# Adapter and LoRA kernel on one core: x of a pair in one load, four raw batches, six batches turned in blocks

## The chip, the cores and the metric

The kernel runs on one core of a Trainium2 chip. The metric is device time in microseconds (us), the median of some runs. Beside the runs there is one execution taken by the hardware profiler, whose span (first to last instruction) is what the rows below are counted in.

## The reference

For each of 8 batches of 128 x 512 values, an adapter (one of 16 matrices of 512 x 512) is picked by an id, and y = x w^T. Then a routed LoRA layer works on y:

```python
w = weight[adapter_ids]
y = einsum('bij,bkj->bik', x, w)
q = y[:, 107:127, :].mean(axis=1)
routing = softmax(q @ router_W.T + router_b)          # 8 experts of rank 16
base = y @ W.T + b
t = einsum('bsd,erd->bser', y, A)
lora = einsum('bser,eor,be->bso', t, B, routing) * 2.0
return x + base + lora
```

All of it is float32.

## The kernel before

x, the adapters and the weights come from HBM with the contraction in the 128 partitions, x and an adapter in four chunks of 128. The batches are worked on in four pairs (PAIRS = 4; g is the pair, b the batch). For each batch TensorE makes y = x w^T with 512 columns (y_raw, L475, or y_split, L484) into a PSUM bank. y then has to be turned, so that its 512 features lie in the partitions. From the turned y of both batches of a pair come t (project_t, L513), four output chunks of the base layer (base, L517), and behind the softmax over the experts the LoRA part of each chunk (lora, L522); VectorE adds bias and x (finish, L413) and SyncE stores the pair.

Precision: a raw product takes float32 operands in two passes; a split one has each operand as a high and a low part in a faster type, and takes three products (hi x hi, hi x lo, lo x hi) for each chunk. ScalarE makes the high part (hi_x, hi_wc, hi_yT, hi_az, hi_b) and VectorE the rest by a subtraction (lo_x and so on). Batches 0 to RAW - 1 = 2 are raw, the others are split. y, t and the weights of the second layer are always split.

Turning: for batches below ON_PE = 4 ScalarE copies y to SBUF (copy_y, L258), TensorE transposes it in four products (transpose_y, L497), and hi_yT and lo_yT read the result in PSUM. For the others VectorE transposes in blocks of 32 x 32 (turn, L377 and 378) into y_turn, and four DMAs of 64 KB (move_blocks, L210) carry the blocks to their partitions in yT_raw:

```python
def move_blocks(b):
    sp.wait_ge(y_turned, b - ON_PE + 1)
    for n in range(NT):
        sp.dma_start(yT_raw[b % 2][:, n]..., y_turn[b % 2][n * T:(n + 1) * T]...)
            .then_inc(yT_in[b - ON_PE], 16)
```

The order of the work is written out by hand for every engine; semaphores tie the engines together, and an instruction that waits holds all that stand behind it on its engine. SyncE (SP in the rows) issues the loads: wc of batch 0 in three pieces, x of batch 1, wc of batch 1 in halves, then x by pairs, wc by halves, and the weights of the second layer (rest) in three pieces among them; behind all loads come store(0), the moves of batches 4 and 5, store(1), the moves of 6 and 7, store(2) and the last store in four. ScalarE issues one load, x of batch 0, at its start. TensorE begins with WARM_UPS = 10 products on zeros (L537).

In the loop over g (L572) TensorE makes half of y_split(2g+2), project_t(g) and the router's logits(g), the other half, all of y_split(2g+3), and then base and lora of the four chunks. project_t(g) waits for the turned y of both batches of pair g (yT_lo_ready), logits(g) for the router parts of VectorE, lora for tsT_lo.

Of the kernel before, what the change touches and what calls it, by code (L numbers as in the profile page):

```python
# [18 lines left out]
def adapter_lora_kernel(nc, xT, ids, wcT, rest, out):  # L19
# [12 lines left out]
    RAW = 3  # L32
    WARM_UPS = 10
    ON_PE = 4
# [4 lines left out]
    with ExitStack() as ctx:  # L39
# [114 lines left out]
        def x_arrived(b):  # L154
            return x_in[b if b < 2 else b // 2 + 1]

        def wc_arrived(b, c):
            return first_wc_in[min(c, HALF)] if b == 0 else wc_in[b - 1][c // HALF]
# [10 lines left out]
        def _(sp):  # L169
# [4 lines left out]
            def load_wc(b, chunks):  # L174
                sp.dma_start(wc_raw[:, b, chunks, :].rearrange("p c o -> p (c o)"),
                             wcT[bass.ds(a[b], 1), :, chunks, :].rearrange("a p c o -> (a p) (c o)"))\
                    .then_inc(wc_arrived(b, chunks.start), 16)
# [15 lines left out]
            load_wc(2, half_of(0))  # L193
            load_rest(0, slice(0, FIRST))
            load_wc(2, half_of(1))
            load_rest(1, slice(FIRST, SECOND))
            load_rest(2, slice(SECOND, THIRD))
            load_wc(3, half_of(0))
            load_wc(3, half_of(1))
            for g in range(2, PAIRS):  # L200
                load_x(g)
                for b in (2 * g, 2 * g + 1):
                    load_wc(b, half_of(0))
                    load_wc(b, half_of(1))
# [5 lines left out]
            def move_blocks(b):  # L210
                sp.wait_ge(y_turned, b - ON_PE + 1)
                for n in range(NT):
                    sp.dma_start(yT_raw[b % 2][:, n].rearrange("p c s -> p (c s)"),
# [121 lines left out]
        def _(dve):  # L335
# [312 lines left out]
```

## Time and profile before

| | us |
|---|---|
| runs of the kernel before, median of 3 | 76.84 (76.49 to 78.28) |
| the profiled execution, its own time | 75.62 |
| its span | 73.9 |
| TensorE, VectorE, ScalarE busy | 67.7, 42.0, 28.9 |
| all loads and stores | 15.30 MB by DMA, 12.08 MB of it read from HBM |

The profiled execution has 1.7 us outside its span. A TensorE instruction counts as busy to its modelled end, so two in a row overlap; how often the engine takes a new one shows in the starts. "PEld" is the load of the weights of a product, which runs beside the product ahead of it.

### The profile page before, as it was taken

Reading aid. Unit: us, or ns where it says so; the run is one execution under the profiler, and the core shown is the slowest. Engines: PE = TensorE matmul, PEld = TensorE weight load, DVE = VectorE, ACT = ScalarE, POOL = GpSimd, SP = SyncE. Lnnn points to the kernel's source line nnn. Section 1 sums busy time; section 2 is a strip of 40 time slices with the busy share of each in tenths; the row PEclk is TensorE's granted clock in tenths of the full one; section 3 lists DMA queues with packets and bytes.
Section 4 is the critical chain, followed back from the end, with each engine's and each line's share of the span. In section 5 each row is a group of like instructions: output and inputs, shape, how many; then the busy total and the mean of one; then the engine's idle time right before and its main releaser. Section 6 shows DMA issues by size and latency. Waiting matters only on the chain.

```text
span 73.9 us, 1130 instructions
## 1 busy us (share of the span) xinstructions
PE 67.7 (92%) x406; PEld 54.0 (73%) x406; DVE 42.0 (57%) x102; ACT 28.9 (39%) x59; POOL 1.2 (2%) x10
## 2 busy tenths in 40 slices
PE   3994999999999999999959999999999999999930
PEld 1322334535699998999648999989789999999920
DVE  1000000046988999979984898799832379241620
ACT  3400003239668998359059990301500330240000
POOL 6000000000000000000000000000000000000000
PEclk9999999999999999999999999999999999999999
DMA  0458899999999999998700443006014420420142
GB/s 0 142 152 284 299 418 421 398 417 419 404 417 404 406 408 406 413 406 319 293 13 13 100 108 71 0 0 284 4 40 93 96 59 0 195 98 0 53 160 71
DMA packets 6918, 15.30 MB, mean 207 GB/s; under 512 B 768, under 2 KB 3328, under 8 KB 6912
## 3 DMA queue, kind: packets, MB, share of 16 engines
q1 hardware_dynamic: 6768, 14.97, 54.5%
q10 hardware_dynamic: 144, 0.26, 1.0%
q8 instruction: 3, 0.05, 0.3%
q14 instruction: 3, 0.02, 0.1%
HBM read 12.08 MB, written 2.10 MB: 192 GB/s over the span
## 4 chain that ended last, share of the span: by engine, by line
PE 86%; DMA 5%; SPq 3%; issue 2%; DVE 1%
PE ps_o L509 31%; PE ps_y L480 12%; PE ps_o L526 8%; PE ps_t L509 8%; DMA wc_raw<-in_wcT_dram 5%; PE ps_o L480 5%; PE ps_y L491 4%; PE ps_y L493 4%; PE ps_y L492 4%; PE ps_yT L491 3%; SPq L170 3%; PE ps_yT L493 2%; PE ps_yT L492 2%; PE ps_yT L502 2%; PE ps_l L532 1%
## 5 line engine op out<-in xcount | busy, mean ns | idle before, releaser
L509 PE MATMUL ps_o<-yT_hi,az_hi 128*128 128x256 f32 x64 | 18.1, 283 | 0.0
L509 PE MATMUL ps_o<-yT_lo,az_hi 128*128 128x256 f32 x64 | 17.9, 279 | 0.0
L509 PE MATMUL ps_o<-yT_hi,az_lo 128*128 128x256 f32 x64 | 17.9, 279 | 0.0
L509 PEld LDWEIGHTS ps_o<-yT_hi,az_hi 128*128 128x128 f32 x64 | 12.0, 188 | 0.1
L509 PEld LDWEIGHTS ps_o<-yT_hi,az_lo 128*128 128x128 f32 x64 | 12.0, 188 | 0.1
L509 PEld LDWEIGHTS ps_o<-yT_lo,az_hi 128*128 128x128 f32 x64 | 12.0, 188 | 0.0
L357 DVE TENSOR_TENSOR wc_lo<-wc_raw,wc_hi 128x1024 fp32r<-128x1024 f32 x10 | 11.8, 1217 | 0.0
L364 DVE TENSOR_TENSOR yT_lo<-ps_yT,yT_hi 128x512 fp32r<-128x512 f32 x4 | 2.8, 688 | 14.2 <-ACT yT_hi L266 14.2
L415 DVE SCALAR_TENSOR_TENSOR o_sb<-ps_o,rest_raw,xT_raw 128x256 f32<-128x256 f32 x16 | 7.2, 477 | 6.0 <-PE ps_o L526 6.0
L480 PE MATMUL ps_y<-wc_raw,xT_raw 128*128 128x512 f32 x16 | 9.1, 712 | 1.0 <-DMA wc_raw<-in_wcT_dram 1.0
L279 ACT CAST wc_hi<-wc_raw 128x1024 fp32r<-128x1024 f32 x10 | 10.0, 1056 | 0.0
L480 PEld LDWEIGHTS ps_y<-wc_raw,xT_raw 128*128 128x128 f32 x16 | 3.4, 229 | 6.0 <-issue 4.2
L285 ACT ACTIVATE expd<-logit,nmax 128x8 f32<-128x8 f32 x8 | 2.3, 293 | 10.2 <-DVE nmax L397 10.2
L260 ACT COPY y_sb<-ps_y 128x512 f32<-128x512 f32 x3 | 1.8, 584 | 10.5 <-PE ps_y L480 9.4
L269 ACT CAST yT_hi<-yT_raw 128x512 fp32r<-128x512 f32 x4 | 2.5, 620 | 8.3 <-DMA yT_raw<-y_turn 8.3
L537 PE MATMUL ps_l<-warm 128*128 128x512 bf16 x10 | 4.4, 631 | 1.3 <-DVE warm L419 1.3
L491 PE MATMUL ps_y<-wc_hi,xT_hi 128*128 128x512 f32 x12 | 4.9, 411 | 0.0
L509 PE MATMUL ps_t<-yT_hi,az_hi 128*128 128x256 f32 x16 | 4.9, 305 | 0.0
L493 PE MATMUL ps_y<-wc_hi,xT_lo 128*128 128x512 f32 x12 | 4.7, 393 | 0.0
L492 PE MATMUL ps_y<-wc_lo,xT_hi 128*128 128x512 f32 x12 | 4.7, 393 | 0.0
L526 PE MATMUL ps_o<-tsT_hi,b_hi 128*128 128x256 f32 x16 | 4.6, 290 | 0.0
L526 PE MATMUL ps_o<-tsT_lo,b_hi 128*128 128x256 f32 x16 | 4.5, 283 | 0.0
(61 smaller groups left out, 106.1 us busy)
## 6 DMA issues: line engine op xcount, KB each, us to landing
wc_raw<-in_wcT_dram SPq DMA_DIRECT2D x15, 512.0 KB, 14.4
xT_raw<-in_xT_dram SPq DMA_DIRECT2D x3, 512.0 KB, 13.7
out_dram<-o_sb SPq DMA_DIRECT2D x3, 512.0 KB, 3.2
rest_raw<-in_rest_dram SPq DMA_DIRECT2D x2, 512.0 KB, 11.1
yT_raw<-y_turn SPq DMA_DIRECT2D x16, 64.0 KB, 2.1
rest_raw<-in_rest_dram SPq DMA_DIRECT2D x1, 534.0 KB, 9.5
wc_raw<-in_wcT_dram SPq DMA_DIRECT2D x2, 256.0 KB, 4.0
out_dram<-o_sb SPq DMA_DIRECT2D x4, 128.0 KB, 2.0
```

The source lines that it names most:

```text
L269: copy(yT_hi[b // 2 % 2][:, :, b % 2, :].rearrange("p c (n s) -> p c n s", n=NT), yT_raw[b % 2].rearrange("p n c s -> p c n s")).then_inc( ...
L279: copy(flat(wc_hi[b % 2][:, half_of(h), :]), flat(wc_raw[:, b, half_of(h), :]))\
L357: tt(flat(wc_lo[b % 2][:, part_h, :]), flat(wc_raw[:, b, part_h, :]), flat(wc_hi[b % 2][:, part_h, :]).bitcast(F32), ALU.subtract).then_in ...
L364: tt(yT_lo[pair][:, :, i, :], per_chunk(ps_yT[:]), yT_hi[pair][:, :, i, :].bitcast(F32), ALU.subtract).then_inc(yT_lo_ready, 1)
L415: stt(out=o_sb[:, g, c], in0=ps_o[c][:, 0:N2].rearrange("p (b s) -> p b s", b=2), scalar=bias[:, c:c + 1], in1=xT_raw[:, 2 * g:2 * g + 2, ...
L480: last = mm(bank[:], xT_raw[:, b, c, :], wc_raw[:, b, c, :], start=(c == 0), stop=(c == C - 1))
L491: mm(bank[:], xT_hi[i][:, c, :], wc_hi[i][:, c, :], start=(c == 0), stop=False)
L492: mm(bank[:], xT_hi[i][:, c, :], wc_lo[i][:, c, :], start=False, stop=False)
L493: last = mm(bank[:], xT_lo[i][:, c, :], wc_hi[i][:, c, :], start=False, stop=(c == C - 1))
L509: last = mm(bank[:, 0:N2], stat[:, n, c, :], mov[pair][:, c].rearrange("p b s -> p (b s)"), start=(c == 0 and k == 0), stop=(stop and c == ...
L526: last = mm(ps_o[c][:, 0:N2], stat[:, cols], mov[:].rearrange("p b s -> p (b s)"), start=False, stop=(k == 2))
L537: mm(ps_l[:], warm[:, 0:P], warm[:], start=True, stop=True)
```

## The change

It touches the order of all engines but GpSimd:

- x of batches 0 and 1 comes in one load of 512 KB (rows of 4 KB), issued by ScalarE at its start; wc of batch 0 comes in two loads of 512 KB, as that of the other batches.
- 12 warm-ups in place of 10.
- Batch 3 is raw too (RAW = 4), into the bank ps_yT, and its x and wc are not split any more.
- Batches 2 and 3 are turned in blocks, as 4 to 7 (ON_PE = 2). ScalarE issues the four moves of batch 2, and SyncE those of batch 3 behind its last load.
- In the loop TensorE makes all of y_split(2g+2) ahead of project_t(g), and base(g, 0) ahead of y_split(2g+3). VectorE's order follows it.

```diff
-    RAW = 3
-    WARM_UPS = 10
-    ON_PE = 4
+    RAW = 4
+    WARM_UPS = 12
+    ON_PE = 2
...
-        x_in = [sem(f"x{b}_in") for b in range(2)] + [sem(f"x_pair{g}_in") for g in range(1, PAIRS)]
-        first_wc_in = [sem(f"wc0_in{n}") for n in range(3)]
-        wc_in = [[sem(f"wc{b}_in{n}") for n in range(2)] for b in range(1, B)]
+        x_in = [sem(f"x_pair{g}_in") for g in range(PAIRS)]
+        wc_in = [[sem(f"wc{b}_in{n}") for n in range(2)] for b in range(B)]
...
         def y_bank(b):
-            return ps_yT if b >= ON_PE and b % 2 else ps_y
+            return ps_yT if b % 2 else ps_y
...
+        def move_blocks(queue, b):
+            queue.wait_ge(y_turned, b - ON_PE + 1)
+            for n in range(NT):
+                queue.dma_start(yT_raw[b % 2][:, n].rearrange("p c s -> p (c s)"),
+                                y_turn[b % 2][n * T:(n + 1) * T].rearrange("p k c s -> p k (c s)"))\
+                    .then_inc(yT_in[b - ON_PE], 16)
...
-            load_wc(0, slice(0, 1))
-            load_wc(0, slice(1, HALF))
-            load_wc(0, half_of(1))
-            sp.dma_start(flat(xT_raw[:, 1]), flat(xT[0, :, 1])).then_inc(x_arrived(1), 16)
-            load_wc(1, half_of(0))
-            load_wc(1, half_of(1))
+            for b in range(2):
+                load_wc(b, 0)
+                load_wc(b, 1)
...
+            move_blocks(sp, 3)
             for g in range(1, PAIRS - 1):
                 store(g - 1)
-                move_blocks(2 * g + 2)
-                move_blocks(2 * g + 3)
+                move_blocks(sp, 2 * g + 2)
+                move_blocks(sp, 2 * g + 3)
...
-            act.dma_start(flat(xT_raw[:, 0]), flat(xT[0, :, 0])).then_inc(x_arrived(0), 16)
+            act.dma_start(xT_raw[:, 0:2].rearrange("p b c s -> p (b c s)"), xT[0].rearrange("p b c s -> p (b c s)"))\
+                .then_inc(x_arrived(0), 16)
...
             copy_y(1, ps_o[3])
+            hi_yT(1)
             hi_az(0)
-            hi_yT(1)
             hi_az(1)
             hi_az(2)
             hi_b()
-            copy_y(2, ps_y)
+            exponent(0)
             hi_az(3)
-            exponent(0)
+            hi_tsT(0)
+            move_blocks(act, 2)
             hi_az(4)
-            hi_tsT(0)
-            hi_yT(2)
-            hi_x(3)
-            hi_wc(3)
             hi_x(4)
             hi_wc(4)
-            copy_y(3, ps_y)
-            hi_yT(3)
+            hi_yT(2)
             hi_x(5)
             hi_wc(5)
+            hi_yT(3)
...
             for g in range(1, PAIRS):
+                ahead = 2 * g + 2 < B
                 router_parts(g)
-                finish(g - 1, 3)
-                if 2 * g + 3 < B:
-                    lo_wc(2 * g + 3)
+                if ahead:
+                    lo_wc(2 * g + 3, (0,))
+                    turn(2 * g + 2)
+                    lo_wc(2 * g + 3, (1,))
                 logits(g)
-                if 2 * g + 3 < B:
-                    lo_x(2 * g + 3)
                 routing(g)
-                if 2 * g + 2 < B:
-                    turn(2 * g + 2)
                 lo_tsT(g)
-                if 2 * g + 3 < B:
+                if ahead:
                     turn(2 * g + 3)
+                finish(g, 0)
...
             base(0, 0)
-            transpose_y(2)
+            pe.wait_ge(q_ready, 2)
+            for c in range(C):
+                y_raw(3, c, ps_yT)
             pe.wait_ge(az_lo_ready, 3)
             base(0, 1)
             pe.wait_ge(b_lo_ready, 1)
             lora(0, 0)
             lora(0, 1)
-            pe.wait_ge(az_lo_ready, 4)
-            base(0, 2)
-            lora(0, 2)
-            for c in range(C):
-                y_split(3, c)
-            pe.wait_ge(az_lo_ready, 5)
-            base(0, 3)
-            transpose_y(3)
-            lora(0, 3)
+            for c in range(2, C):
+                pe.wait_ge(az_lo_ready, c + 2)
+                base(0, c)
+                lora(0, c)
 
             for g in range(1, PAIRS - 1):
-                if g > 1:
-                    pe.wait_ge(y_turned, 2 * g - 3)
-                y_split(2 * g + 2, 0)
-                y_split(2 * g + 2, 1)
+                pe.wait_ge(y_turned, 2 * g - 1)
+                for c in range(C):
+                    y_split(2 * g + 2, c)
                 project_t(g)
                 logits(g)
-                y_split(2 * g + 2, 2)
-                y_split(2 * g + 2, 3)
-                if g > 1:
-                    pe.wait_ge(y_turned, 2 * g - 2)
-                else:
-                    pe.wait_ge(q_ready, 2 * g + 2)
+                base(g, 0)
+                pe.wait_ge(y_turned, 2 * g)
                 for c in range(C):
                     y_split(2 * g + 3, c)
-                base(g, 0)
                 base(g, 1)
```

The rest of the diff is the further order of VectorE: around the loop it turns batches 2 and 3, and inside it finish(g, 3) and lo_x(2g+5) have come to the end of a round.

SyncE's queue, before, from the last two loads (wc_raw<-in_wcT_dram) on; yT_raw<-y_turn are the moves of blocks, out_dram<-o_sb the stores:

```order
L175 ISA
L175 DMA wc_raw<-in_wcT_dram 128x1024
L208 DMA out_dram<-o_sb 128x1024
L213 DMA yT_raw<-y_turn 128x1x128 x8
L208 DMA out_dram<-o_sb 128x1024
```

The same place now:

```order
L178 ISA
L178 DMA wc_raw<-in_wcT_dram 128x1024
L165 DMA yT_raw<-y_turn 128x1x128 x4
L209 DMA out_dram<-o_sb 128x1024
L165 DMA yT_raw<-y_turn 128x1x128 x8
```

Four moves, those of batch 3, now stand between the last load and the first store.

ScalarE, before, from the softmax of pair 0 (expd) to the high parts of wc of batch 3:

```order
L285 ACTIVATE expd,esum<-logit,nmax 128x8 x2
L252 CAST az_hi<-rest_raw 128x512
L292 ACTIVATE tsT_hi<-ps_t,rout 128x128 x2
L266 CAST yT_hi<-ps_yT 128x4x128
L274 CAST xT_hi<-xT_raw 128x512
L279 CAST wc_hi<-wc_raw 128x1024 x2
```

Now, from the same softmax to that of pair 1:

```order
L280 ACTIVATE expd,esum<-logit,nmax 128x8 x2
L247 CAST az_hi<-rest_raw 128x512
L287 ACTIVATE tsT_hi<-ps_t,rout 128x128 x2
L165 DMA yT_raw<-y_turn 128x1x128 x4
L247 CAST az_hi<-rest_raw 128x512
L269 CAST xT_hi<-xT_raw 128x512
L274 CAST wc_hi<-wc_raw 128x1024 x2
L264 CAST yT_hi<-yT_raw 128x4x128
L269 CAST xT_hi<-xT_raw 128x512
L274 CAST wc_hi<-wc_raw 128x1024 x2
L264 CAST yT_hi<-yT_raw 128x4x128
L280 ACTIVATE expd,esum<-logit,nmax 128x8 x2
```

The split of batch 3 is gone, the moves of batch 2 have come, and the two casts of turned y (batches 2 and 3) read yT_raw, which the moves fill.

TensorE, before, in the loop from the last product of project_t (ps_t) over the logits (ps_l) to the second half of the even batch's y (ps_y):

```order
L509 MATMUL ps_t<-yT_lo,az_hi 128x256
L532 MATMUL ps_l<-part,ones 128x16
L491 MATMUL ps_y<-wc_hi,xT_hi 128x512
L492 MATMUL ps_y<-wc_lo,xT_hi 128x512
L493 MATMUL ps_y<-wc_hi,xT_lo 128x512
```

The same place now:

```order
L504 MATMUL ps_t<-yT_lo,az_hi 128x256
L527 MATMUL ps_l<-part,ones 128x16
L504 MATMUL ps_o<-yT_hi,az_hi 128x256
L504 MATMUL ps_o<-yT_hi,az_lo 128x256
L504 MATMUL ps_o<-yT_lo,az_hi 128x256
```

The even batch's y is complete ahead of project_t, and the first base chunk (ps_o) has moved from behind the odd batch's y to the place in front of it.

## Rows read from the trace of the kernel before

**Rows 1.** The page, parts 1 and 2: busy time, slices of 1.85 us.
```profile
PE 67.7 (92%) x406; PEld 54.0 (73%) x406; DVE 42.0 (57%) x102; ACT 28.9 (39%) x59; POOL 1.2 (2%) x10
...
PEclk9999999999999999999999999999999999999999
DMA  0458899999999999998700443006014420420142
```

**Rows 2.** The chain of waits: start, us, what.
```profile
19.90 1.41 PE ps_t L509 x12
...
22.95 0.44 PE ps_yT L502 x4
...
27.07 0.35 PE ps_o L526 x3
...
29.57 0.23 PE ps_y L491
...
33.83 1.42 PE ps_t L509 x12
...
36.87 0.95 issue
...
55.18 2.83 PE ps_o L509 x24
...
62.26 1.42 PE ps_t L509 x12
```

**Rows 3.** Timeline of TensorE: start, us, engine, line, what, idle before.
```profile
6.74 5.37 PE L480 MATMUL ps_y<-wc_raw,xT_raw 128*128 128x512 f32 x8 [1.02 <-DMA wc_raw<-in_wcT_dram]
...
9.43 0.33 PEld L480 LDWEIGHTS ps_y<-wc_raw,xT_raw 128*128 128x128 f32 x1 [0.52 <-DMA wc_raw<-in_wcT_dram]
10.22 0.19 PEld L480 LDWEIGHTS ps_y<-wc_raw,xT_raw 128*128 128x128 f32 x1 [0.46 <-issue]
10.65 0.19 PEld L480 LDWEIGHTS ps_y<-wc_raw,xT_raw 128*128 128x128 f32 x1 [0.24 <-issue]
```

**Rows 4.** DMA issues at 2.97, 5.08, 20.09 us: count, KB, us to landing.
```profile
wc_raw<-in_wcT_dram SPq DMA_DIRECT2D x1, 256.0 KB, 3.6
...
wc_raw<-in_wcT_dram SPq DMA_DIRECT2D x1, 512.0 KB, 6.3
...
wc_raw<-in_wcT_dram SPq DMA_DIRECT2D x1, 512.0 KB, 16.7
```

**Rows 5.** Windows: stretch, busy times, granted clock, DMA share, GB/s.
```profile
4.00:6.00 2.00, 1.71 (x5) 0.30 (x2) 0.00 (x0) 0.00 (x0) 0.00 (x0) 1.00 0.64 186
...
20.00:34.00 14.00, 14.00 (x103) 13.11 (x102) 12.86 (x29) 10.89 (x21) 0.00 (x0) 1.00 1.03 409
```

**Rows 6.** Timeline of SyncE's queue: start, us in the queue, what, count.
```profile
2.97 1.44 SPq L175 DMA_DIRECT2D wc_raw<-in_wcT_dram  x3
...
5.08 0.85 SPq L175 DMA_DIRECT2D wc_raw<-in_wcT_dram  x2
...
20.09 0.95 SPq L175 DMA_DIRECT2D wc_raw<-in_wcT_dram  x1
...
53.46 5.42 SPq L213 DMA_DIRECT2D yT_raw<-y_turn  x8
```

**Rows 7.** The page, part 5: the warm-ups (busy, mean ns).
```profile
L537 PE MATMUL ps_l<-warm 128*128 128x512 bf16 x10 | 4.4, 631 | 1.3 <-DVE warm L419 1.3
```

**Rows 8.** DMA queues, 39 to 41 us: packets, MB, share of 16 engines.
```profile
q1 hardware_dynamic: 144, 0.07, 14.5%
```

**Rows 9.** Timeline of VectorE and ScalarE, batch 7.
```profile
55.22 0.72 DVE L378 STREAM_TRANSPOSE y_turn<-ps_yT 128x512 f32<-128x512 f32 x1 [1.11 <-PE ps_yT L493]
...
60.39 0.62 ACT L269 CAST yT_hi<-yT_raw 128x512 fp32r<-128x512 f32 x1 [1.96 <-DMA yT_raw<-y_turn]
...
61.05 0.69 DVE L369 TENSOR_TENSOR yT_lo<-yT_raw,yT_hi 128x512 fp32r<-128x512 f32 x1
```

**Rows 10.** Windows, project_t(1) to project_t(3).
```profile
33.83:62.26 28.43, 27.48 (x193) 25.17 (x192) 21.77 (x53) 11.12 (x24) 0.00 (x0) 1.00 0.29 89
```

More of the change, by code:

```diff
@@ L172, in _, with load_wc @@
                 skip_runtime_bounds_check_because="each load of an adapter checks its own address against the table")
[L174 to L177, printed above, removed]
+            def load_wc(b, h):
+                sp.dma_start(wc_raw[:, b, half_of(h), :].rearrange("p c o -> p (c o)"),
+                             wcT[bass.ds(a[b], 1), :, half_of(h), :].rearrange("a p c o -> (a p) (c o)"))\
+                    .then_inc(wc_in[b][h], 16)
             def load_x(g):
@@ L202, in _ @@
                 for b in (2 * g, 2 * g + 1):
-                    load_wc(b, half_of(0))
-                    load_wc(b, half_of(1))
+                    load_wc(b, 0)
+                    load_wc(b, 1)
             def store(g):
@@ L208, in store @@
                 sp.dma_start(out[g], o_sb[:, g].rearrange("p c b s -> p c (b s)")).then_inc(stored[g], 16)
[L210 to L213, printed above, removed]
-                                 y_turn[b % 2][n * T:(n + 1) * T].rearrange("p k c s -> p k (c s)"))\
-                        .then_inc(yT_in[b - ON_PE], 16)
+            move_blocks(sp, 3)
             for g in range(1, PAIRS - 1):
                 store(g - 1)
-                move_blocks(2 * g + 2)
-                move_blocks(2 * g + 3)
+                move_blocks(sp, 2 * g + 2)
+                move_blocks(sp, 2 * g + 3)
             store(PAIRS - 2)
@@ L351, in lo_x, with lo_wc @@
                     .then_inc(xT_lo_ready, 1)
-            def lo_wc(b):
-                for h in range(2):
+            def lo_wc(b, halves=range(2)):
+                for h in halves:
                     part_h = half_of(h)
@@ L420, in _ @@
             lo_yT(0)
+            lo_yT(1)
             lo_az(0)
-            lo_yT(1)
             dve.wait_ge(rest_in[0], 16)
@@ L425, in _ @@
             lo_az(1)
+            turn(2)
+            logits(0)
             lo_az(2)
-            lo_b()
-            logits(0)
-            lo_az(3)
             dve.wait_ge(mask_ready, 1)
             routing(0)
+            lo_b()
+            lo_tsT(0)
+            lo_az(3)
+            turn(3)
             lo_az(4)
-            lo_tsT(0)
-            lo_yT(2)
-            lo_x(3)
-            lo_wc(3)
-            for b in range(2):
-                dve.wait_ge(x_arrived(b), 16)
+            lo_x(4)
+            dve.wait_ge(x_arrived(0), 16)
             finish(0, 0)
             finish(0, 1)
-            lo_x(4)
             lo_wc(4)
+            lo_yT(2)
             finish(0, 2)
+            lo_x(5)
+            finish(0, 3)
             lo_yT(3)
             for g in range(1, PAIRS):
+                ahead = 2 * g + 2 < B
                 router_parts(g)
-                finish(g - 1, 3)
-                if 2 * g + 3 < B:
-                    lo_wc(2 * g + 3)
+                if ahead:
+                    lo_wc(2 * g + 3, (0,))
+                    turn(2 * g + 2)
+                    lo_wc(2 * g + 3, (1,))
                 logits(g)
-                if 2 * g + 3 < B:
-                    lo_x(2 * g + 3)
                 routing(g)
-                if 2 * g + 2 < B:
-                    turn(2 * g + 2)
                 lo_tsT(g)
-                if 2 * g + 3 < B:
+                if ahead:
                     turn(2 * g + 3)
+                finish(g, 0)
                 if 2 * g + 4 < B:
@@ L461, in _ @@
                     lo_wc(2 * g + 4)
-                finish(g, 0)
                 finish(g, 1)
-                if 2 * g + 2 < B:
+                if ahead:
                     lo_yT(2 * g + 2)
                 finish(g, 2)
-                if 2 * g + 3 < B:
+                if ahead:
                     lo_yT(2 * g + 3)
+                if 2 * g + 4 < B:
+                    lo_x(2 * g + 5)
+                if g < PAIRS - 1:
+                    finish(g, 3)
             finish(PAIRS - 1, 3)
@@ L477, in y_raw @@
                     pe.wait_ge(x_arrived(b), 16)
[L478 to L479 removed]
+                if c % HALF == 0:
+                    pe.wait_ge(wc_in[b][c // HALF], 16)
                 last = mm(bank[:], xT_raw[:, b, c, :], wc_raw[:, b, c, :], start=(c == 0), stop=(c == C - 1))
```

19 lines of the change are left out of this document (7 added, 12 removed).

## The prediction

> **What bounds the kernel now.** I read the page's head first: TensorE is busy for 67.7 of 73.9 us, VectorE 42.0, ScalarE 28.9, and the DMA engines are full for the first half of the span and little used after it [rows 1]. So either TensorE or what feeds it sets the end. The chain of waits says where [rows 2]: once TensorE has begun at 6.74 us [rows 3] it is all TensorE but for one idle stretch of 0.95 us at 36.87; ahead of it stand the loads, behind it one VectorE instruction and the last store. At the start the engine runs at half speed: the weight loads of two passes of the same form start 0.79 us apart up to 10.22 and 0.43 us apart from there, and last 0.33 us and 0.19 [rows 3], which are the two levels of its clock (1.2 and 2.4 GHz), although the page's row of the granted clock shows 9 throughout [rows 1]. The loads land in the order in which SyncE issued them, at 409 GB/s [rows 4, 5, 6]: the load of batch 1's first wc half, issued at 5.08 us, lands 6.3 us later at 11.4; the last, issued at 20.09, lands 16.7 us later at 36.8. The queue is that deep. In the kernel before no block move is put behind it: the first stand behind store(0), which waits for the first pair to be finished, and by then the loads are in.
>
> **The start.** Before, the first landing is a load of 256 KB in 2 KB rows (2.97 + 3.6 = 6.6 us) and the fifth, wc of batch 1, at 11.4: four loads in 4.8 us, 1.2 us each, though two of them have 256 KB and two 512 KB [rows 4, 6]. 512 KB at 409 GB/s are 1.28 us, so 128 rows cost about the same at 2 KB as at 4 KB. Now wc of batch 0 comes in two loads and x of batch 1 has left this queue (it rides in ScalarE's one load at 0.8 us). The same wc half of batch 1 is the third load, at 6.65 + 2 x 1.28 = 9.2 us, 2.2 us earlier than 11.4, and so is everything behind it. The two more warm-ups last 2 x 0.44 us [rows 7] and shorten the pause ahead of the first real product, which was 1.02 us [rows 3]. Whether the clock then rises earlier is open; it would give at most half of the slow stretch 6.74 to 10.22, 1.7 us. I keep both: TensorE as early as before, or 1.5 us earlier.
>
> **TensorE up to the projection of pair 1.** Before, project_t(0) starts at 19.90, and with the logits and the first base product it is 22.95. From there the new order is: batch 3 raw, 8 passes x 0.43 = 3.44 (it replaces 12 products of 0.23, 2.8 us, and two transposes of 0.44 go); three base chunks x 1.41 = 4.25; four lora chunks x 0.35 = 1.4; all of y_split(4), 2.75 [rows 2]. Sum 34.8 us, or 33.3 with the faster start. The engine itself gains a few tenths by the change. Then it comes to project_t(1), which waits for the turned batches 2 and 3.
>
> **The wait that the change adds.** Batch 3 is turned in blocks now. VectorE has its transpose done 0.7 us after y is (some 25.5 to 27.1 us), and SyncE then issues four block moves. By the program they stand right behind the last load in SyncE's own queue, and at 26 us eight loads of it or so are still to land. The landings of before come in issue order with no exception among those I looked up [rows 4, 6], so I take it that the blocks of batch 3 move after the last load. That load landed at 36.8; 2.2 us earlier by the start; 1.0 us later because the blocks of batch 2, from ScalarE's queue, now use the same engines (128 data packets and their marks took 14.5% of 16 engines x 2 us = 4.6 us [rows 8], so the 512 packets of a batch take about 16.5, 1.0 us of all 16). So the last load is in at 35.6, and batch 3's own 512 packets are in 1.0 us later, at 36.6. From landing to use the trace has batch 7: ScalarE's cast starts at 60.39, VectorE's subtraction at 61.05 and lasts 0.69, so 1.4 us [rows 9]. project_t(1) starts at 38.0. TensorE has been idle 3.2 to 4.7 us. Behind that wait stand on ScalarE exponent(1), on VectorE the router parts, the split of wc(5) and turn(4): nothing of them can fill the gap, since TensorE's next instruction is the one that waits. The bounds: 34.4 for the blocks' landing if neither batch's packets cost time and the last engine is quicker than the others' lag of before; 38.2 if the start gains only the 0.6 us of the 256 KB that left the queue. I take 36.6, from the rows nearest to it.
> The Trainium skill ("DMA: Bandwidth & Descriptors", Queues, rings and completion order) says the same of the mechanism: SyncE and ScalarE own one ring each on every DMA engine, and a ring's descriptors are consumed in order. By that rule batch 2's blocks (ScalarE) share the engines with the loads and batch 3's (SyncE) wait for them; the landings in issue order above agree.
>
> **ScalarE and batch 2.** Four issues cost its queue what they cost SyncE's, 5.42 / 8 = 0.68 us each, 2.7 us in all [rows 6], ahead of the last az cast and the splits of batch 4. y_split(4) is wanted at 30.5 to 32; ScalarE is done with wc(4) at about 28.5 to 29.6, VectorE some 2 us after. I cost this at nothing; it would show as an idle TensorE ahead of y_split(4), up to 1 us.
>
> **From there to the end.** From project_t(1) to project_t(3) TensorE took 28.43 us, 27.48 of them busy [rows 2, 10]. Of these 1.49 (half of y_split(4)) now come ahead of it: 26.0. The idle 0.95 goes, because the splits of batch 5 are now done in two halves around the turn and wanted later. In its place comes a new wait. Before, y of batch 7 was ready at 55.18, the turn started at 55.22 and the subtraction ended at 61.74: 6.5 us, covered by four base and four lora chunks, 7.1 us [rows 2, 9]. Now base(2,0) stands ahead of y_split(7), so the cover is 5.7 us: at least 0.85 late. And turn(7) stands behind lo_tsT(2) on VectorE, which works through both halves of lo_wc(7), the softmax and two subtractions first; I reckon 0.6 us more (0 to 1.3). Stall 1.4 us. (The same order ahead of pair 2 is covered by y_split(6), 2.8 us more.) From project_t(3) to the end of the span stay 73.9 - 62.26 = 11.6 us.
> Sum: 38.0 + 26.0 + 1.4 + 11.6 = 77.0 us span, and with the 1.7 us that lie around it in the profiled run (75.62 - 73.9) 78.7, 3.1 us or 4% over that run's own time. The runs shown have a median of 76.84, 1.2 us over it; I take that to be the unsettled clock at the start, which the wait at 38 us would swallow in the new kernel, since that wait is set by the loads and not by TensorE. So I don't add it: 78.8.
>
> **Rivals.** (B) The blocks aren't held by the loads, as if each DMA went on its own. For it: nothing small was ever behind a load in this trace. Against it: the order of the landings. Then TensorE goes on at 33.3 to 34.8, and the end is 26.0 + 1.4 + 11.6 + 1.7 = 40.7 later: 74.0 to 75.5, 74.8, not slower than before. It decides from the point where the blocks land before 32 us. (C) The blocks are held, and in the 3 to 5 idle us TensorE's clock falls to 1.2 GHz. The 0.95 us of idling at 36.87 didn't lower it [rows 2, 3]; at the start a pause and 3.5 us of slow work cost 1.7 us. That price again: 80.5. The skill ("TensorE: Matmul & The Clock Gate", The HAM clock gate) says that an idle engine goes back to half rate, which speaks for this rival; the trace has no idling long enough to show it. (D) The start gains little, since bytes and not rows set its pace (186 GB/s from 4 to 6 us against 409 later would speak for that [rows 5]): blocks in at 38.2, 80.4 us. That the change doesn't do what it says I exclude: the listing of the queues shows the moves behind the loads.
>
> **Chances.** The held blocks without more 0.55, with a range of its own of 77.2 to 79.9 (blocks in at 35.1 to 37.8), of which 0.20 lie within 2% of 76.84 (75.3 to 78.4); B 0.15 (0.12 faster, 0.03 within); C 0.17 and D 0.13 (0.03 of them within). Faster by over 2% 0.12, within 0.26, slower 0.62; 2% is about what a measurement here tells from no change. The range leaves out B and the top of C: 76.3 to 81.3.
>
> **What would show it.** Right: TensorE idle for 3 to 5 us near 33 to 38 us in the chain, a DMA of yT_raw ahead of it; block moves issued near 26 us that take some 10 us to land, where others take 2; a second idle stretch of 1 to 2 us ahead of the last ps_t; loads done near 35. Wrong: blocks of batch 3 landing 2 to 4 us after issue; the last load later than 37; passes 0.86 us apart after the gap (C); a gap ahead of y_split(4) (ScalarE's issues cost something).

## The result, and the profile after

| | before | after |
|---|---|---|
| runs beside each other, median of 10 each | 75.99 us (75.36 to 78.28) | 82.68 us (81.90 to 83.89) |
| ratio, 95% interval | | 1.085 (1.078 to 1.091) |
| the profiled execution: its own time, its span | 75.62, 73.9 | 81.89, 80.2 |
| project_t(1), project_t(3) start | 33.83, 62.26 | 39.65, 68.45 |

The change makes the kernel 6.7 us slower by the medians of all runs; the ratio, here and below, compares the fast runs of both kernels alone (those within 1.5% of the quickest), and by it the change costs 8.5%, 6.4 us. The profiled executions lie 6.3 us apart, in time and in span. Nearly all of it is there when project_t(1) starts (5.8 us). From there to project_t(3) it takes 28.80 us for 28.43, and from project_t(3) to the end 11.75 for 11.64.

Parts 1 and 2 of the page of the changed kernel, in slices of 2.0 us, for [rows 1]:

```profile
PE 68.2 (85%) x396; PEld 53.8 (67%) x396; DVE 40.0 (50%) x101; ACT 25.6 (32%) x54; POOL 1.2 (2%) x10
...
PE   3993999999999999920299999999999995899950
PEclk9999999999999999996556999999999999999999
DMA  0648999999999999992502301310523141150051
```

TensorE is busy for as long as before (68.2 us for 67.7), in a span 6.3 us longer. One hole in its row is new, and under it the granted clock falls. The DMA engines are full until 36 us and all but empty in the slice behind that, in the middle of the hole (34.5 to 39.65). The chain of waits (start, us, what) says what is in it; it answers to [rows 2]:

```profile
22.67 3.45 PE ps_yT L475 x8
26.14 0.73 DVE y_turn L370
...
28.22 1.32 SPq L165
...
29.58 8.65 DMA yT_raw<-y_turn
38.25 0.63 ACT yT_hi L264
38.90 0.70 DVE yT_lo L361
39.61 0.04 issue
39.65 2.93 PE ps_t L504 x12
...
68.45 1.69 PE ps_t L504 x12
```

Batch 3's raw products start at 22.67, its turn at 26.14, and its fourth block move, issued at 29.58, takes 8.65 us. In the kernel before, where no load stands ahead of them, all sixteen moves take 2.1 to 2.8. How long a DMA was under way is in the DMA issues, one issue a line (count, KB, us to landing): the first wc load (issued at 3.71), the last wc load (20.2), ScalarE's moves of batch 2 (the first at 23.0, the last at 25.0) and two of SyncE's of batch 3 (the first at 26.9, the third at 28.2). It answers to [rows 4]:

```profile
wc_raw<-in_wcT_dram SPq DMA_DIRECT2D x1, 512.0 KB, 3.9
...
wc_raw<-in_wcT_dram SPq DMA_DIRECT2D x1, 512.0 KB, 17.3
...
yT_raw<-y_turn ACTq DMA_DIRECT2D x1, 64.0 KB, 7.3
...
yT_raw<-y_turn ACTq DMA_DIRECT2D x1, 64.0 KB, 10.2
...
yT_raw<-y_turn SPq DMA_DIRECT2D x1, 64.0 KB, 9.5
...
yT_raw<-y_turn SPq DMA_DIRECT2D x1, 64.0 KB, 8.6
```

The last load is in at 20.2 + 17.3 = 37.5 us, and the last block of batch 3 at 38.2, right behind it. The end of both hangs on one of the 16 DMA engines. From 36.6 to 37.9 us the queue that holds the loads and batch 3's moves (q1) is busy for 6.2% of the 16 engines' time, which is one engine (packets, MB, share):

```profile
q1 hardware_dynamic: 42, 0.03, 6.2%
```

Batch 2's moves come in another queue and weren't quick either: the four landed at 30.3, 31.8, 33.3 and 35.1, some 1.5 us apart and the last 1.8. The DMA queues between 27 and 33 us, q1 with the loads and q10 with batch 2's moves, show why (packets, MB, share of 16 engines):

```profile
q1 hardware_dynamic: 572, 2.08, 87.8%
q10 hardware_dynamic: 564, 0.26, 15.3%
```

What that does on ScalarE stands in its timeline (start, us, what; idle time before in brackets):

```profile
26.69 1.99 ACT L274 CAST wc_hi<-wc_raw 128x1024 fp32r<-128x1024 f32 x2
35.16 0.62 ACT L264 CAST yT_hi<-yT_raw 128x512 fp32r<-128x512 f32 x1 [6.48 <-DMA yT_raw<-y_turn]
...
36.20 1.99 ACT L274 CAST wc_hi<-wc_raw 128x1024 fp32r<-128x1024 f32 x2
38.25 0.62 ACT L264 CAST yT_hi<-yT_raw 128x512 fp32r<-128x512 f32 x1
```

ScalarE waits 6.5 us for batch 2, then splits batch 5 (x and wc), and comes to batch 3 at 38.25, just as its blocks are in. So two things end together there, the landing and ScalarE's work, and the profile alone can't say which of them decides. TensorE's timeline across the gap:

```profile
34.11 0.39 PE L488 MATMUL ps_y<-wc_hi,xT_lo 128*128 128x512 f32 x1
39.65 0.58 PE L504 MATMUL ps_t<-yT_hi,az_hi 128*128 128x256 f32 x1 [5.15 <-DVE yT_lo L361]
...
40.25 0.42 PE L504 MATMUL ps_t<-yT_lo,az_hi 128*128 128x256 f32 x1
40.46 0.42 PE L504 MATMUL ps_t<-yT_hi,az_hi 128*128 128x256 f32 x1
...
43.76 0.28 PE L504 MATMUL ps_o<-yT_lo,az_hi 128*128 128x256 f32 x1
43.87 0.28 PE L504 MATMUL ps_o<-yT_hi,az_hi 128*128 128x256 f32 x1
```

It idles for 5.15 us, then takes products of 256 columns every 0.21 us, and from 43.5 us every 0.12. The windows over the gap, the slow stretch and what follows (stretch, busy times of PE, PEld, DVE, ACT, POOL, then granted clock, DMA share, GB/s) give the clock; they stand beside [rows 10], where it was 1.00:

```profile
36.00:38.00 2.00, 0.00 (x0) 0.00 (x0) 2.00 (x5) 2.00 (x3) 0.00 (x0) 0.69 0.23 70
38.00:43.50 5.50, 3.85 (x18) 3.85 (x19) 4.48 (x10) 0.82 (x3) 0.00 (x0) 0.50 0.25 99
43.50:46.00 2.50, 2.50 (x17) 2.25 (x17) 1.08 (x7) 1.85 (x8) 0.00 (x0) 0.98 0.44 100
```

After an idle stretch the engine worked at 1.2 GHz, the lower of its two levels, until 43.5. At the start of the span the chain shows something that I hadn't looked at, SyncE's read of the ids from HBM, ahead of every load. It is shown after and, below it, before:

```profile
1.68 1.83 SPq L173
```

```profile
1.68 1.09 SPq L170
```

So the first load goes out at 3.71 for 2.97 [rows 6].

### The profile page after: what moved, and what is told of

Same layout as the page of the kernel before. It is cut to its first block, busy times and chain, and to the rows that moved or that the text cites. A ratio compares the mean times of both kernels' runs of the same rounds, so it can differ in the third digit from the quotient of the medians.

```text
span 80.2 us, 1106 instructions
## 1 busy us (share of the span) xinstructions
PE 68.2 (85%) x396; PEld 53.8 (67%) x396; DVE 40.0 (50%) x101; ACT 25.6 (32%) x54; POOL 1.2 (2%) x10
## 4 chain that ended last, share of the span: by engine, by line
PE 31%; DMA 30%; SPq 15%; DVE 13%; ACT 4%; issue 3%
DMA yT_raw<-y_turn 18%; DMA wc_raw<-in_wcT_dram 13%; PE ps_o L504 11%; SPq L165 8%; PE ps_t L504 8%; PE ps_yT L475 4%; DVE y_turn L370 3%; SPq L173 3%; DVE wc_lo L349 3%; SPq L178 3%; DVE yT_lo L361 3%; PE ps_y L475 2%; ACT yT_hi L264 2%; PE ps_o L521 2%; PE ps_yT L488 1%
## 5 line engine op out<-in xcount | busy, mean ns | idle before, releaser
L349 DVE TENSOR_TENSOR wc_lo<-wc_raw,wc_hi 128x1024 fp32r<-128x1024 f32 x8 | 9.5, 1208 | 0.0
L475 PE MATMUL ps_y<-wc_raw,xT_raw 128*128 128x512 f32 x16 | 7.7, 604 | 1.5 <-DMA wc_raw<-in_wcT_dram 1.4
L356 DVE TENSOR_TENSOR yT_lo<-ps_yT,yT_hi 128x512 fp32r<-128x512 f32 x2 | 1.4, 690 | 15.3 <-ACT yT_hi L261 15.3
L504 PEld LDWEIGHTS ps_t<-yT_hi,az_hi 128*128 128x128 f32 x16 | 3.5, 221 | 7.2 <-DVE yT_lo L361 6.9
L264 ACT CAST yT_hi<-yT_raw 128x512 fp32r<-128x512 f32 x6 | 3.7, 620 | 14.1 <-DMA yT_raw<-y_turn 14.1
L274 ACT CAST wc_hi<-wc_raw 128x1024 fp32r<-128x1024 f32 x8 | 8.0, 1048 | 0.0
L361 DVE TENSOR_TENSOR yT_lo<-yT_raw,yT_hi 128x512 fp32r<-128x512 f32 x6 | 4.1, 688 | 7.3 <-ACT yT_hi L264 7.2
L504 PE MATMUL ps_t<-yT_lo,az_hi 128*128 128x256 f32 x16 | 5.0, 314 | 0.0
L504 PE MATMUL ps_t<-yT_hi,az_lo 128*128 128x256 f32 x16 | 5.0, 314 | 0.0
L521 PE MATMUL ps_o<-tsT_hi,b_lo 128*128 128x256 f32 x16 | 4.5, 280 | 0.0
## 6 DMA issues: line engine op xcount, KB each, us to landing
rest_raw<-in_rest_dram SPq DMA_DIRECT2D x2, 512.0 KB, 11.4
```

Source lines behind the costliest of these rows:

```text
L264: copy(yT_hi[b // 2 % 2][:, :, b % 2, :].rearrange("p c (n s) -> p c n s", n=NT), yT_raw[b % 2].rearrange("p n c s -> p c n s")).then_inc( ...
L274: copy(flat(wc_hi[b % 2][:, half_of(h), :]), flat(wc_raw[:, b, half_of(h), :]))\
L349: tt(flat(wc_lo[b % 2][:, part_h, :]), flat(wc_raw[:, b, part_h, :]), flat(wc_hi[b % 2][:, part_h, :]).bitcast(F32), ALU.subtract).then_in ...
L361: tt(yT_lo[pair][:, :, i, :].rearrange("p c (n s) -> p c n s", n=NT), yT_raw[i].rearrange("p n c s -> p c n s"), yT_hi[pair][:, :, i, :].r ...
L475: last = mm(bank[:], xT_raw[:, b, c, :], wc_raw[:, b, c, :], start=(c == 0), stop=(c == C - 1))
L504: last = mm(bank[:, 0:N2], stat[:, n, c, :], mov[pair][:, c].rearrange("p b s -> p (b s)"), start=(c == 0 and k == 0), stop=(stop and c == ...
```

## The experiments

The medians are of 10 runs (e1, e3, e9), 8 (e10), 7 (e12) or only 4 (the others), compared with the kernel before on the same chip (its medians 75.6 to 76.0). Two theories of the hole stood against each other: the loads in front hold batch 3's blocks (the queue), or ScalarE, held by batch 2 and then busy with batch 5, comes too late for batch 3 (the order). Diffs are against the changed kernel except where said.

**The moves of batch 3 ahead of the last five loads (e1), ScalarE's order (e2), both (e3).**

```diff
             for g in range(2, PAIRS):
+                if g == PAIRS - 1:
+                    move_blocks(sp, 3)
                 load_x(g)
...
-            move_blocks(sp, 3)
```

> Edit: SyncE issues the four block moves of batch 3 ahead of its last five loads (x of pair 3, wc of batches 6 and 7) and not behind them. Theory 1 (SyncE's queue alone makes TensorE wait at project_t(1)): the moves land by 32 us, project_t(1) starts at 34.5 instead of 39.65, no half-rate stretch follows, 7 us less: about 75.5. Theory 2 (ScalarE is held as long by batch 2's blocks: 35.1 us in the profile, and then still splits batch 5 for 3 us): the blocks of batch 3 land early and lie there, ScalarE's cast of them starts 3 us after that of batch 2, project_t(1) at 36 to 39.6 us; about 78 to 82.

```diff
-            hi_yT(2)
             hi_x(5)
             hi_wc(5)
+            hi_yT(2)
             hi_yT(3)
```

> Edit: ScalarE casts x and wc of batch 5 ahead of its wait for batch 2's blocks. Theory 1 (SyncE's queue decides): the blocks of batch 3 still land at 38.2 us, project_t(1) at 39.6, no change (82 to 83). Theory 2 (ScalarE's order decides alone): hi_yT(3) comes at 35.7 instead of 38.25, project_t(1) at 37.1, 2.5 us less and less of the half-rate stretch: 79.

> Both edits of the two runs ahead: moves of batch 3 ahead of the last five loads, and ScalarE's split of batch 5 ahead of its wait for batch 2. If the two waits are in parallel and nothing else holds project_t(1), it starts at 34.5 (TensorE has no idle stretch there), the clock stays at 2.4 GHz, and the span is 80.2 - 5.1 - 1.9 = 73.2 plus up to 1 us more ahead of project_t(3): 75 to 76 us. If a third thing holds it (VectorE), it stays over 78.

| | us | ratio to before | span | project_t(1) starts |
|---|---|---|---|---|
| e1 | 76.38 | 1.001 (0.996 to 1.006) | 75.0 | 35.90 |
| e2 | 82.05 | 1.083 (1.075 to 1.091) | 80.2 | 39.76 |
| e3 | 75.80 | 0.999 (0.994 to 1.003) | 74.8 | 35.14 |

In e1 the moves are issued at 28.4, 1.6 us later than in the changed kernel, and TensorE no longer stops. The DMA issues from 28 to 32 us of e1 show batch 3's moves, with the median of the four:

```profile
yT_raw<-y_turn SPq DMA_DIRECT2D x4, 64.0 KB, 2.5
```

2.5 us instead of 8.6 to 9.5, and 6.3 us of the kernel's time (82.68 - 76.38), for a place in the order of a queue with the same bytes moved. The edit does this in two ways at once: the moves have hardly a load ahead of them, and the five loads, which SyncE now issues only when batch 3 is turned (x of pair 3 at 31.7 us instead of 13.5), are out of the way of the other moves too. Batch 2's moves, in ScalarE's queue, gain as well (3.8 to 4.8 us for 7.3 to 10.2). e2 frees ScalarE and gains nothing. Its timeline of ScalarE:

```profile
35.73 0.62 ACT L264 CAST yT_hi<-yT_raw 128x512 fp32r<-128x512 f32 x1 [3.90 <-DMA yT_raw<-y_turn]
38.37 0.62 ACT L264 CAST yT_hi<-yT_raw 128x512 fp32r<-128x512 f32 x1 [2.02 <-DMA yT_raw<-y_turn]
```

ScalarE is through with all else 2.0 us before batch 3 lands, and batch 3 is cast at 38.37 as before at 38.25. The queue decides, and the order of ScalarE adds nothing. Nor does it once the blocks come early: e1 and e3 aren't told apart by their intervals, and in neither does TensorE wait for more than 0.35 us ahead of project_t(1). (That e1's starts 0.8 us later goes with the first products, for which the clock was at its lower level in the profiled execution of e1; its moves of batch 3 are issued 1.3 us later than e3's.)

**The moves of batch 3 in ScalarE's queue (e11).** Is it that queue, or would any do?

```diff
-            move_blocks(sp, 3)
...
             hi_x(4)
+            move_blocks(act, 3)
             hi_wc(4)
             hi_yT(2)
```

> Edit to the changed kernel: ScalarE, not SyncE, issues the block moves of batch 3 (behind its cast of x of batch 4). Theory (order within one queue): in ScalarE's queue nothing but batch 2's blocks is ahead; but that queue shares each DMA engine with the loads, and batch 2's four moves took 1.5 us each there. Batch 3's four follow them at the same pace from 35.1 us, faster once the loads end at 37.5: last one in at 38 to 39.5, project_t(1) at 39.5 to 41, no gain: 82 to 84. Rival (SyncE's queue alone is what holds them): in by 32 us, 76 to 77.

82.24 us, 1.085 (1.080 to 1.091); the cast of batch 3, in ScalarE's timeline:

```profile
38.68 0.62 ACT L263 CAST yT_hi<-yT_raw 128x512 fp32r<-128x512 f32 x1 [0.20 <-DMA yT_raw<-y_turn]
```

Nothing is gained. In ScalarE's queue a move takes turns with the loads, packet for packet (544 and 575 from 27 to 33 us), and passes at the pace of about one for each load; the eight of both batches last until the loads end too. The cause is therefore wider than "behind the last load in SyncE's queue": in either queue batch 3's moves are done only when the loads are.

**The gap filled with 23 products of zeros (e4),** so that the clock stays up; they cost nothing where the engine would idle.

```diff
                     y_split(2 * g + 2, c)
+                if g == 1:
+                    pe.wait_ge(logit_ready, 1)
+                    for _ in range(23):
+                        mm(ps_l[:], warm[:, 0:P], warm[:], start=True, stop=True)
                 project_t(g)
```

> Edit: 23 warm-up products (bf16, 512 columns, 0.22 us each at full rate, 5 us in all) stand between y_split(4) and project_t(1). The wait itself stays. If the half-rate stretch from 39.65 to 43.5 us costs what it seems (the products of 3.85 us at half rate, 1.9 us) and its loss reaches the end: 80.8. If behind the wait VectorE and the block moves set the end anyway, the clock's 1.9 us are hidden in part: 81.5 to 82.7.

81.36 us, 1.068 (1.061 to 1.076), 1.3 us less than the changed kernel. In the windows the clock is 1.00 now:

```profile
36.00:38.00 2.00, 2.00 (x11) 0.92 (x10) 1.60 (x4) 2.00 (x4) 0.00 (x0) 1.00 0.24 75
38.00:43.50 5.50, 5.50 (x39) 4.16 (x37) 4.72 (x9) 1.30 (x2) 0.00 (x0) 1.00 0.24 97
```

Between project_t(1) and project_t(3) the profile shows 27.92 us for 28.80, 0.9 us less, where the products had lost 1.9 us (3.85 us of work at half rate). It looks as if half of the loss had been hidden, but another thing hides it. TensorE waits 2.16 us ahead of project_t(3) for 1.15, and the chains say for what. Here are turn(7) and the last block move of batch 7, in e4 and then in the changed kernel:

```profile
60.82 0.63 DVE y_turn L370
...
63.34 3.36 DMA yT_raw<-y_turn
```

```profile
62.36 0.63 DVE y_turn L370
...
64.89 2.13 DMA yT_raw<-y_turn
```

Counted from project_t(1) (40.20 and 39.65), turn(7) comes at 20.6 us for 22.7, so all of the loss is won back up to there. Then that one move took 3.36 us in the profiled execution of e4; in every other trace here it took 2.1. The two quickest runs of e4, 80.83 and 81.05, lie 0.6 to 0.8 us below the profiled one (81.67), which fits a single late move; they weren't profiled. What the clock costs at the end is therefore read from the runs, and they say it coarsely: the ratios 1.068 and 1.085 are 1.2 us apart, or 0.4 to 2.0 with both intervals taken together.

**The loop's order back (e6).** My forecast had put the wait ahead of project_t(3) down to base(2,0), which left too few products behind y of batch 7.

```diff
                 logits(g)
-                base(g, 0)
                 pe.wait_ge(y_turned, 2 * g)
                 for c in range(C):
                     y_split(2 * g + 3, c)
+                base(g, 0)
                 base(g, 1)
```

> Edit to the changed kernel: base(g, 0) again stands behind y_split(2g+3), as before. Theory (the cover of batch 7's turn has become 1.4 us too short): the idle 1.2 us ahead of project_t(3) goes, or most of it; 1 us less: 81.7. Rival: the turn of batch 7 starts when VectorE is through with the softmax, not when y is ready (0.65 us later in the profile), and with y 1.4 us earlier VectorE is no earlier: then project_t(3) starts as late as now, no change (82.4 to 82.9).

82.21 us, 1.084 (1.078 to 1.090): the same as the changed kernel. TensorE's wait is nearly gone, 0.23 us for 1.15, and project_t(3) isn't earlier:

```profile
68.78 0.39 PE L504 MATMUL ps_t<-yT_hi,az_hi 128*128 128x256 f32 x1 [0.23 <-DVE yT_lo L361]
```

Counted from project_t(1), 28.34 us for 28.80, and some 0.3 of that is the clock, which came back 0.5 us sooner behind project_t(1) in this execution. Of the 0.9 us taken from the wait next to nothing is seen, so the wait was slack for the most part. What sets project_t(3) is when VectorE comes to turn(7). The chain of waits of e6, before it:

```profile
56.90 1.13 DVE wc_lo L349
58.03 0.63 DVE y_turn L370
...
60.99 0.40 DVE picked L396 x4
61.42 0.64 ACT tsT_hi L287 x2
62.08 0.61 DVE tsT_lo L402 x2
62.69 0.63 DVE y_turn L370
```

VectorE goes from job to job, and turn(7) stands behind all of pair 2's routing. In the changed kernel it starts at 62.36.

**The start alone, on the kernel before (e7), and undone in the changed kernel (e5).** e7 has x of batches 0 and 1 in ScalarE's one load, wc of batch 0 in halves, 12 warm-ups; e5 gives x of batch 0 alone to ScalarE and x of batch 1 back to SyncE, behind wc of batch 0:

```diff
-            for b in range(2):
-                load_wc(b, 0)
-                load_wc(b, 1)
+            load_wc(0, 0)
+            load_wc(0, 1)
+            sp.dma_start(flat(xT_raw[:, 1]), flat(xT[0, :, 1])).then_inc(x_arrived(1), 16)
+            load_wc(1, 0)
+            load_wc(1, 1)
...
-            act.dma_start(xT_raw[:, 0:2]..., xT[0]...).then_inc(x_arrived(0), 16)
+            act.dma_start(flat(xT_raw[:, 0]), flat(xT[0, :, 0])).then_inc(x_arrived(0), 16)
```

> Edit to the kernel BEFORE: only the start of the change (x of the first pair in one load of 512 KB by ScalarE, wc of batch 0 in two halves, 12 warm-ups). The ids are read 0.7 us later, the first product waits for 512 KB instead of 256 KB and starts at 7.7 instead of 6.7, but behind it all products have their data. If TensorE runs at the full clock from there (as in the changed kernel's profile) batch 0 is done at 11.2 instead of 12.1 us: up to 0.9 us less. If it is slow for 3.5 us as in the profile of before, it is done at 12.9, 0.8 us more. Mean of these: no change, 75.2 to 76.5.

> Edit to the changed kernel: x of batches 0 and 1 as before (256 KB each, x of batch 0 from ScalarE at the start, x of batch 1 in SyncE's queue behind wc of batch 0); all else stays. Theory (SyncE reads the ids behind ScalarE's 512 KB: its read takes 1.83 us in the changed kernel and 1.09 before): the read goes back to 1.1 us, the first wc load is issued at 3.0 us instead of 3.7 and lands 0.7 us earlier, at 6.9, TensorE begins at 6.9. The loads end as late as before (0.7 us won, 0.6 to 1.2 us lost by the 256 KB that is back in the queue), and project_t(1) hangs on their end: no change of the time within 0.6 us. Rival: the late read is chance, and the first landing stays at 7.6.

e7: 76.86 us, 1.001 (0.992 to 1.010). The start by itself gives nothing, and the interval rests on two of its four runs. Three of the four have a mean granted clock of 0.977, and the profiled one shows where: TensorE runs at half rate from 7.8 to 11.3 us. Those three took 76.6 to 77.4 us, the fourth, with 1.00, 75.46. e5: 81.96 us, 1.080 (1.074 to 1.085), which isn't told from the changed kernel. But the read of the ids goes with the size of ScalarE's load; the chains of e7 and of e5:

```profile
1.68 1.84 SPq L169
```

```profile
1.71 1.09 SPq L173
```

With 512 KB ahead of it in the other queue the read takes 1.74 to 1.84 us in nine traces and 2.05 in one, with 256 KB 1.09 to 1.13 in four. e5's first load goes out at 3.00, and batch 3's cast is at 38.32 all the same.

**Batches 2 and 3 turned by TensorE, as before (e8), and VectorE's order (e9), with x as before (e10) and 14 warm-ups (e12).** e8 undoes the part of the change that makes the waits and keeps the rest; the moves of batches 4 to 7 stay.

```diff
-    ON_PE = 2
+    ON_PE = 4
...
-            move_blocks(sp, 3)
...
-            move_blocks(act, 2)
...
-            pe.wait_ge(q_ready, 2)
+            transpose_y(2)
...
+                if c == 3:
+                    transpose_y(3)
```

> Edit to the changed kernel: batches 2 and 3 are turned by TensorE again (copies by ScalarE, 4 transposes of 0.44 us in all each); batch 3 stays raw, the start and the order in the loop stay as changed. Theory (block moves among the loads are the whole cost of the change): no idle stretch ahead of project_t(1), no half-rate stretch; TensorE does 0.9 us more, 75 to 76.5. Rival (raw batch 3 or the order of the loop costs 1 us or more by itself): 77 or more.

76.27 us, 1.005 (0.999 to 1.011). project_t(1) starts at 36.17, project_t(3) at 63.01, 26.84 us later. From finish(1,0) to turn(7) VectorE pauses only for ScalarE's two answers in the softmax (0.75 and 0.69 us), and the pause ahead of that is in its timeline:

```profile
43.73 0.48 DVE L407 SCALAR_TENSOR_TENSOR o_sb<-ps_o,rest_raw,xT_raw 128x256 f32<-128x256 f32 x1 [1.05 <-PE ps_o L519]
```

finish(g,0), which waits for TensorE's lora, stands ahead of the splits for the next pair. e9 is e8 with these swapped, e10 adds e5's edit, e12 two more warm-ups. The swap:

```diff
                 if ahead:
                     turn(2 * g + 3)
-                finish(g, 0)
                 if 2 * g + 4 < B:
                     lo_x(2 * g + 4)
                     lo_wc(2 * g + 4)
+                finish(g, 0)
```

> Edit to the run with batches 2 and 3 turned by TensorE (76.3): VectorE splits x and wc of batch 2g+4 ahead of finish(g, 0) and not behind it. Theory: from finish(1, 0) at 43.7 us to turn(7) at 56.6 VectorE works without a pause, ahead of it stands 1.05 us of idling for TensorE's chunk; the end of the run hangs on turn(7). The idling goes: 0.8 to 1.0 us less, 75.3. Rival: the later finish(1, 0) to finish(1, 2) or the blocks of batch 5 hold something else: 76.3 or more.

> The same with x of batches 0 and 1 loaded as before: TensorE begins 0.7 us earlier (7.0 for 7.7 us), since the ids are read 0.7 us earlier. If the early part is TensorE's and the late one VectorE's, 0.3 to 0.7 us less than the run without it: 74.8; rival: the late part alone decides, no difference.

> The same with 14 warm-ups for 12. At half rate (0.43 us each) they last until 7.3 us and leave no pause ahead of the first product. If the pause is what lets TensorE begin at half rate in some executions, its runs scatter less (under 0.6 us) and lie 0.3 us lower in the median; rival: it begins 0.3 us later and nothing else changes.

| | us | ratio to before | span |
|---|---|---|---|
| e9 | 76.06 (75.28 to 76.74) | 1.000 (0.995 to 1.005) | 73.6 |
| e10 | 75.04 (74.60 to 75.18) | 0.992 (0.990 to 0.995) | 73.4 |
| e12 | 75.04 (74.58 to 75.92) | 0.989 (0.984 to 0.994) | 73.4 |

e9's profiled span is 1.2 us under e8's, but 0.9 of that is there at project_t(0) already, ahead of anything the swap moves; from project_t(1) to project_t(3) it takes 26.59 us for 26.84. turn(7), no longer held by VectorE's list, waits for TensorE instead (0.29 us). So the swap gives 0.25 us by the profile, and the medians don't tell it from nothing. e10 lies 0.8% under the kernel before, a small gain, but its interval leaves out no change. Its runs scatter less than e9's (0.6 us from the fastest to the slowest for 1.5), and the granted clock of the single runs goes with that. Five of e9's ten have 1.00 and took 75.3 to 75.7 us, five have 0.977, as three of e7's, and took 76.4 to 76.7. None of the 15 runs of e10 and e12 has it, and none of the 46 of the kernel before that ran beside the experiments; of e1's ten six have it, and its profile has TensorE at half rate from 8.0 to 11.5 us. So x in one load brings about half of the executions a slow stretch at the start, for some 1.1 us. By what isn't shown: in the profiles of e1 and e7 TensorE had stood for 2.4 and 2.2 us ahead of the first product, in the others for 0.5 to 1.8. (Of e5's four runs, with x as before and the wait still there, one has 0.937 and took 82.5 us.) With x as before two more warm-ups make no difference; with x in one load they weren't tried. The chain of e10 ahead of turn(7) is of VectorE again:

```profile
49.79 1.13 DVE wc_lo L350
...
55.58 0.63 DVE y_turn L371
```

turn(7) is at 55.58, where the changed kernel has it at 62.36.

## Why the prediction was right or wrong

Forecast 78.8 us (76.3 to 81.3), measured 82.68. The direction and the mechanism that I gave the most weight were right; the time lies above the range. Two terms failed. The landing of the last load was mis-sized, so project_t(1) comes 1.65 us later than forecast, and the clock behind the wait was put at nothing in the sum, which is 1.4 us up to project_t(3). The end adds 0.15 us, and 0.7 are how far the median lies above the profiled execution. By its steps:

- **The wait (rightly seen, mis-sized).** Block moves some 10 us under way, 5.15 us of an idle TensorE ahead of project_t(1), a second short wait ahead of project_t(3): all this is in the profile, and e1 takes the first of them away with 6.3 us of the time. I had project_t(1) at 38.0; it starts at 39.65. The term that failed is the landing of the last load, 35.6 forecast and 37.5 measured. The 0.7 us from it to batch 3's last block are a little under the 1.0 forecast, and the 1.4 us to the use are as forecast. That e1 ends the wait and e2 doesn't shows that the loads set it and not ScalarE.
- **The start, inside that term.** I let everything behind wc(1) land 2.2 us earlier, by counting rows. The first half of wc(1) landed at 10.7 for 11.4, 0.7 us earlier, and the last load 0.7 us later, not 1.2 earlier (2.2, less the 1.0 of batch 2's moves). Three things ate 1.5 us of the gain: the read of the ids takes 0.7 us longer (e5 and e7 show by what), the first landing takes 3.9 us for 3.6 [rows 4], and the two loads behind it land 1.55 us apart, not 1.28. Some 0.4 us more were lost on the way to the last load; by what wasn't tried. This was rival D by its size, and only in part by its reason: bytes set the pace more than I had counted, but the read of the ids, the largest piece, was no part of it. That the bound that I gave for D, 38.2 for the blocks in, is what was measured is luck.
- **The clock fell (rival C, given 0.17).** The gap was 5 us, and the products behind it ran at half rate for 4 us. I priced this with 1.7 us and left it out of the sum; e4 gives 2.1 up to turn(7) by the profile and 1.2 by the ratios, which also allow 1.7. The page that I cited for it (the Trainium skill, "TensorE: Matmul & The Clock Gate", The HAM clock gate) says that an idle array goes back to half rate, and here the trace agrees. Once the wait was forecast, this rival should have had most of the chance, as only a gap of 0.95 us spoke against it. D and C together, at 38.2 for the blocks and with C's price, would have given 82.1.
- **Batch 2's moves and ScalarE, "at nothing".** Right for the time, as e2 shows, and wrong in its picture. The sum of 1.0 us of the engines' time for the batch left out the marks (four times the 4.6 us are 18.6 and not 16.5, so 1.2 us), and 0.9 were taken (15.3% of 6 us); but they came in turns with the loads: the four moves landed over 5 us (30.3 to 35.1), and ScalarE stood for 6.5 us. The Trainium skill ("DMA: Bandwidth & Descriptors", Queues, rings and completion order) has each engine take turns between its queues a packet at a time. The trace agrees that the turns go by packets and not by bytes, with 572 packets of one queue and 564 of the other from 27 to 33 us.
- **project_t(1) to project_t(3).** Forecast 26.0 + 1.4 = 27.4, measured 28.80, and 27.34 in e1, where there is no gap and no slow stretch in this part. Without the clock the sum was right, and by luck, as its reason wasn't. The wait of 1.15 us is there, but the cover that I counted hardly matters: e6 takes 0.9 us from the wait and gains nothing in the medians. It is VectorE's list from finish(1,0) on that sets turn(7). The 1.4 us between 27.4 and 28.80 are the clock's: with it kept up (e4), turn(7) comes 2.1 us sooner behind project_t(1).
- **To the end.** 11.6 forecast, 11.75 measured; around the span 1.7 both.
- **Rival B** (blocks not held) fell with the landings of 7 to 10 us. That nothing small stood behind a load in the trace before meant that the trace couldn't speak against the wait.
- **The median.** I added 0.1 us for the 1.2 by which the runs shown lay over the profiled one. Beside the changed kernel the kernel before had 75.99, 0.4 over its profiled run, and the changed one 0.8 over its own. Its runs fall in two groups by their mean granted clock: seven with 0.957 took 81.9 to 82.3 us, six with 0.937 took 83.0 to 83.9. I had said that the wait would swallow an unsettled clock at the start. The second group speaks against it, but none of its runs was profiled, and where its second slow stretch lies isn't shown.

The change, in sum, is 6.4 us by the ratio: with the moves early (e1) or gone (e8) 0.1 to 0.4 us of it are left, neither of which is told from zero. So by the ratios the start, the warm-ups, the raw batch 3 and the loop's order together cost and bring nothing that can be measured, apart from the slow stretch that x in one load brings at the start of about half of the runs, and the turning of batches 2 and 3 by DMA, while the loads are on, is all of it: some 5.2 us by the wait, which e4 leaves, and 1.2 (0.4 to 2.0) by the clock behind it.

## What to carry to other kernels

Before a small DMA is put into a kernel whose loads are issued far ahead, look at what is still to land and not only at when the small one is issued. In the loads' own queue it lands behind the last of them.
## What the runs showed of the hardware

- SyncE's read of the ids from HBM took 1.74 to 1.84 us (2.05 once) with a load of 512 KB ahead of it in the other queue and 1.09 to 1.13 with 256 KB.
- With x in one load about half of the runs had a mean granted clock 0.02 lower and took some 1.1 us longer (five of ten in e9); with x as before none of 15 (e10, e12).
